# Reordering the first build of a gated delta-rule kernel, and moving three copies from VectorE to ScalarE

## The edit

In the first build the four high matmuls of each of step 0's two gates are issued ahead of the sums of the decays, and the low ones behind them. V is turned without waiting for the taps of q2 and q3, whose banks are others in that build, and k, v and q0 of step 1 are projected behind it, ahead of the first turn of H; ScalarE keeps V and the first taps of k and v of step 1 ahead of the last tanh of step 0. In step 0 VectorE joins W ahead of the first six taps, and ScalarE takes the exponentials of step 0's decay rows earlier. In all steps V is kept by ScalarE in two instructions, with the factor 0.5 taken into kk, and in the first chunks O and the state are copied by ScalarE.

```diff
--- before.py
+++ after.py
@@ -483,7 +483,8 @@
                         was_build = chain
                     if k < 0:
                         break
-                    if FILL[k] in kinds(was_chain, was_build):
+                    own = was_chain is None and was_build == 0 and FILL[k] in ("q2", "q3")
+                    if FILL[k] in kinds(was_chain, was_build) and not own:
                         for signal, step, n in consumed(FILL[k], was_chain, was_build):
                             if step is not None:
                                 signal.wait(pe, step, n)
@@ -510,13 +511,17 @@
                     last = mm(bank[:, 0:B * XW], lhsT=w, rhs=x, start=n == 0, stop=n == len(parts) - 1)
                 last.then_inc(proj_ready.sem, 1)
 
-            def project_gate(step, b):
+            def project_gate_high(step, b):
 
                 c, bank = chunk(step), gate_bank(step, b)
                 wg_hi_done.wait(pe, group(step), 1)
                 parts = [(x[:, c, k, b, HALO:], wg_hi[:, k]) for x in (xb_hi, xb_lo) for k in range(KT)]
                 for n, (x, w) in enumerate(parts):
                     mm(bank[:], lhsT=x, rhs=w, start=n == 0, stop=False)
+
+            def project_gate_low(step, b):
+
+                c, bank = chunk(step), gate_bank(step, b)
                 wg_lo_done.wait(pe, group(step), 1)
                 for k in range(KT):
                     last = mm(bank[:], lhsT=xb_hi[:, c, k, b, HALO:], rhs=wg_lo[:, k], start=False, stop=k == KT - 1)
@@ -661,8 +666,6 @@
 
                 def turn_kv(tile, i, signal):
 
-                    if chain is None and tile == "V":
-                        taps_done.wait(pe, build, 6)
                     bank = claim(tile, chain, build)
                     for b in range(B):
                         last = pe.transpose(bank[:, b * P:(b + 1) * P], kvT[bp_][:, i, b], ident)
@@ -707,10 +710,13 @@
                     pe.wait_ge(su["z"], 1)
                     for b in range(B):
                         broadcast_rows(b)
+                    coef_done.wait(pe, 0, 1)
+                    project_gate_high(0, 0)
+                    taps_done.wait(pe, 0, TILES - 1)
+                    project_gate_high(0, 1)
                     sum_decays()
-                    project_gate(0, 0)
-                    taps_done.wait(pe, 0, TILES - 1)
-                    project_gate(0, 1)
+                    project_gate_low(0, 0)
+                    project_gate_low(0, 1)
                 if run:
                     turn_h(2, chain)
                 if run and build is not None:
@@ -757,7 +763,8 @@
                         turn_x1(1)
                     for b in range(B if chain else 0):
                         claim(f"g{b}", chain, build)
-                        project_gate(chain, b)
+                        project_gate_high(chain, b)
+                        project_gate_low(chain, b)
                     for b in range(B if keeps_state(chain) else 0):
 
                         qs_done.wait(pe, chain, b + 1)
@@ -781,11 +788,11 @@
                     project("v", nxt, build)
                 if finish:
                     project_out(last_step, 0)
-                if nxt is not None and chain == 0:
+                if nxt is not None and chain is None:
                     project("q0", nxt, build)
                 if build is not None:
                     turn_h(0, build)
-                if nxt is not None and chain != 0:
+                if nxt is not None and run:
                     project("q0", nxt, build)
                 if build is not None:
                     join_y(0, build)
@@ -899,7 +906,9 @@
                 m = CH.index(tile)
                 proj_ready.wait(act, step, m + 1)
                 if tile == "k":
-                    silu_done.wait(act, step - 1, 3)
+                    silu_done.wait(act, step - 1, 3 if step > 1 else 1)
+                elif tile == "q0" and step == 1:
+                    silu_done.wait(act, 0, 3)
                 view = conv_bank(tile, step)[:, 0:B * XW].rearrange("p (b t) -> p b t", b=B)
                 fn(conv[:, m], view[:, :, HALO:XW], ACT.Copy, scale=w_conv[:, group(step) * TILES + m, TAPS - 1:TAPS])\
                     .then_inc(tap0_done.sem, 1)
@@ -921,6 +930,15 @@
                 spread_ready.wait(act, step, b + 1)
                 sub_done.wait(act, step - 1, 6)
                 fn(coef[:, b], e_bank(step, b)[:, 0:coef.shape[2]], ACT.Copy).then_inc(coef_done.sem, 1)
+
+            def keep_v(step):
+
+                sk_done.wait(act, step, 1)
+                v_turned.wait(act, step, 1)
+                for b in range(B):
+                    last = fn(v_tok[step % 2][:, b], fill[FILL.index("V") % 3][:, b * P:(b + 1) * P], ACT.Copy,
+                              scale=kk[:, 3, b:b + 1])
+                last.then_inc(v_done.sem, 1)
 
             def high_wg(j):
 
@@ -983,6 +1001,9 @@
                 tanh(qT[0][:, 0:2], 2, 2, 0)
                 for b in range(B):
                     gate_tanh(0, b, gate_bank(0, b))
+                keep_v(0)
+                tap0("k", 1)
+                tap0("v", 1)
                 tanh(qT[0][:, 2:4], 4, 2, 0)
 
             def square_o(step, b):
@@ -1051,7 +1072,7 @@
                         last = fn(bank[:, h * P:(h + 1) * P], bank[:, h * P:(h + 1) * P], ACT.Square, accum_out=qss[:, b, h:h + 1])
                     last.then_inc(qss_done.sem, 1)
 
-                if build is not None:
+                if build is not None and build > 1:
                     tap0("k", build)
                     tap0("v", build)
                 if run:
@@ -1067,6 +1088,8 @@
                         ff_high(1)
                     if finish:
                         square_o(last_step, 1)
+                if chain == 0:
+                    exp_rows(0, 0, 1)
                 if build is not None:
                     tap0("q0", build)
                 if build is not None:
@@ -1097,8 +1120,6 @@
                     copy_ht(1)
                 if build is not None:
                     tap0("q3", build)
-                if chain == 0:
-                    exp_rows(0, 0, 1)
                 if build is not None:
                     tanh(qT[bp_][:, 0:2], 2, 2, build)
                     for b in range(B):
@@ -1154,8 +1175,20 @@
                             sv = state[:, b, h * D:(h + 1) * D]
                             last = fn(sv, sv, ACT.Copy, scale=tcol(T_ETOT, c, b, j, h))
                         last.then_inc(sp_done.sem, 1)
-                if build is not None:
+                if run and build is not None:
                     exp_rows(build, 1)
+                if run and not stateful(chain):
+                    for b in range(B):
+
+                        supd_ready.wait(act, chain, b + 1)
+                        fn(state[:, b], bankY[b][:], ACT.Copy).then_inc(s_done.sem, 1)
+                    for b in range(B):
+                        pd_ready.wait(act, chain, b + 1)
+                        og_done.wait(act, last_step, b + 1)
+                        fn(O[:, b], bankH[b][:].rearrange("p (h t) -> p h t", h=GRP), ACT.Copy).then_inc(o_done.sem, 1)
+                if run and build is not None:
+                    keep_v(build)
+
             def w_high(step):
 
                 ld_w.wait(act, group(step), 16)
@@ -1330,13 +1363,6 @@
                         else:
                             ts(flat(W2[HALF:])[:, i:B * GRP:2], y[HALF:, 0:B * P].rearrange("p (a m) -> p a m", m=HALF), -1.0, None, ALU.mult)                                .then_inc(w_done.sem, 1)
 
-                def keep_v():
-
-                    sk_done.wait(dve, build, 1)
-                    v_turned.wait(dve, build, 1)
-                    stt(out=v_tok[bp_][:], in0=fill[FILL.index("V") % 3][:, 0:B * P].rearrange("p (b t) -> p b t", b=B), scalar=0.5,
-                        in1=kk[:, 3].unsqueeze(2).broadcast_to([P, B, P]), op0=ALU.mult, op1=ALU.mult).then_inc(v_done.sem, 1)
-
                 def substitute(first, end):
 
                     for t in range(first, end):
@@ -1351,9 +1377,11 @@
                                 .then_inc(z_done.sem, 1)
 
                 taken = [0]
+                if chain == 0:
+                    join_w(0)
                 if build is not None:
                     taps(6)
-                if run:
+                if run and chain:
                     join_w(0)
                 if run and build is not None:
                     taps(1)
@@ -1389,7 +1417,7 @@
                     kk_chain.wait(dve, build, 1)
                     nc.vector.tensor_reduce(kk[:, 0], gsel[:], AX.X, ALU.add).then_inc(kk_chain.sem, 1)
                     kk_chain.wait(dve, build, 2)
-                    ts(kk[:, 1], kk[:, 0], EPS_K, None, ALU.add).then_inc(kk_chain.sem, 1)
+                    ts(kk[:, 1], kk[:, 0], 0.25, 0.25 * EPS_K, ALU.mult, ALU.add).then_inc(kk_chain.sem, 1)
                     kk_chain.wait(dve, build, 3)
```

(22 more changed lines are left out.)

## The program it belongs to

```python
qkv = causal_dwconv_silu(x @ qkv_w.T, conv_w)      # 4 taps
q, k = l2norm(q) * DK ** -0.5, l2norm(k)
alpha = exp(log_sigmoid(x @ gk_w.T) / 16)
beta = sigmoid(x @ b_w.T)

def step(Sstate, inp):                             # scanned over the sequence
    q_t, k_t, v_t, a_t, b_t = inp
    Sstate = Sstate * a_t[..., None, None]
    delta = (v_t - einsum('bhk,bhkv->bhv', k_t, Sstate)) * b_t[..., None]
    Sstate = Sstate + einsum('bhk,bhv->bhkv', k_t, delta)
    return Sstate, einsum('bhk,bhkv->bhv', q_t, Sstate)

o = o * rsqrt(mean(o * o) + EPS) * out_norm_w * silu(x @ g_w.T)
x = layernorm(x + o @ o_w.T)
x = layernorm(x + (silu(x @ w_gate.T) * (x @ w_up.T)) @ w_down.T)
```

## Baseline

| what | value |
|---|---|
| time, median of 3 runs (lowest to highest) | 619.73 us (619.51 to 621.94) |
| profiled execution, its own time | 619.47 us |
| its span | 617.7 us |
| TensorE matmuls busy | 571.0 us, 92% |
| VectorE busy | 528.4 us, 86% |
| ScalarE busy | 444.9 us, 72% |
| GpSimd busy | 317.4 us, 51% |
| chain that ended last | TensorE 56%, VectorE 33%, ScalarE 4%, issue 4% |

### Profiler output for the unedited kernel

One profiled execution on the slowest core, in us unless ns is written; L12 is line 12 of the kernel. 1 busy time (PEld: TensorE's weight loads), 2 busy tenths in 40 slices (PEclk: granted clock), 3 DMA queues, 4 the chain that ended last, 5 costly groups with the idle time before them and its releaser, 6 DMA issues.

```text
span 617.7 us, 15587 instructions
## 1 busy us (share of the span) xinstructions
PE 571.0 (92%) x5073; PEld 474.5 (77%) x5073; DVE 528.4 (86%) x2034; ACT 444.9 (72%) x1529; POOL 317.4 (51%) x411
## 2 busy tenths in 40 slices
PE   5767799999989999999899999998999998998995
PEld 5656678787968787879687878796878775998995
DVE  3988979999989998999899989998999988546554
ACT  4537578897777888977778889777788797552331
POOL 3537363757383637573836375738363725243332
PEclk9778889999999999999999999999999999999998
DMA  7432011012111110112111101010101050000000
GB/s 237 149 51 73 4 41 36 7 36 59 36 42 36 42 36 9 34 61 35 42 35 42 36 8 36 9 36 8 36 8 36 10 205 2 1 1 18 3 18 34
DMA packets 15536, 25.43 MB, mean 41 GB/s; under 512 B 4704, under 2 KB 9184, under 8 KB 15072
## 3 DMA queue, kind: packets, MB, share of 16 engines
q1 hardware_dynamic: 15456, 24.44, 14.0%
HBM read 21.75 MB, written 1.11 MB: 37 GB/s over the span
## 4 chain that ended last, share of the span: by engine, by line
PE 56%; DVE 33%; ACT 4%; issue 4%; POOL 1%; DMA 0%; SPq 0%; POOLq 0%; DVEq 0%
PE bank L510 9%; DVE zprod L1346 7%; PE bank L844 7%; DVE zsub L1350 5%; DVE conv L1308 5%; PE bank L541 5%; PE bank L723 4%; PE bank L860 3%; PE bank L659 2%; PE bank L730 2%; DVE R L1431 2%; PE bank L753 2%; PE bank L519 2%; ACT bank L1051 2%; PE bank L650 2%
## 5 line engine op out<-in xcount | busy, mean ns | idle before, releaser
L1308 DVE SCALAR_TENSOR_TENSOR conv<-bank,w_conv,conv 128x256 f32<-128x256 f32 x288 | 125.4, 479 | 15.2 <-ACT conv L904 13.2
L1701 POOL TENSOR_TENSOR HF<-zsub,cst 128x256 f32<-128x256 f32 x32 | 21.6, 695 | 146.8 <-DVE zsub L1350 146.8
L1346 DVE TENSOR_TENSOR zprod<-sub,zsub 128x20 f32<-128x20 f32 (+15 forms) x512 | 85.0, 208 | 0.0
L1350 DVE TENSOR_REDUCE zsub<-zprod 128x4 f32<-128x20 f32 (+15 forms) x512 | 74.8, 188 | 0.0
L510 PE MATMUL bank<-xb_hi,w_hi 128*128 128x262 f32 x192 | 64.8, 337 | 6.2 <-ACT bank L1051 3.7
L904 ACT ACTIVATE conv<-bank,w_conv 128x256 f32<-128x256 f32 x96 | 45.0, 468 | 34.2 <-PE bank L510 32.6
L541 PE MATMUL bank<-wo,OT 128*128 128x256 f32 x256 | 61.6, 385 | 0.0
L1631 POOL TENSOR_TENSOR sub<-coef 128x256 f32<-128x256 f32 (+1 forms) x64 | 58.0, 924 | 0.0
L1672 POOL TENSOR_TENSOR HT<-HF,DT 128x512 f32<-128x512 f32 x32 | 43.3, 1373 | 26.6 <-ACT HF L1042 23.6
L510 PE MATMUL bank<-xb_lo,w_hi 128*128 128x262 f32 x192 | 56.8, 296 | 0.0
L510 PE MATMUL bank<-xb_hi,w_lo 128*128 128x262 f32 x192 | 56.6, 295 | 0.0
(11 more groups left out here) (180 smaller groups left out, 1795.8 us busy)
## 6 DMA issues: line engine op xcount, KB each, us to landing
DT<-cum_rows SPq DMA_DIRECT2D x16, 512.0 KB, 4.8
w_raw<-wqkvT SPq DMA_DIRECT2D x3, 768.0 KB, 4.6
wg_raw<-wgT SPq DMA_DIRECT2D x4, 512.0 KB, 4.1
wo<-owT SPq DMA_DIRECT2D x4, 512.0 KB, 4.0
gx<-gram SPq DMA_DIRECT2D x16, 64.0 KB, 2.1
x_res<-xtok SPq DMA_DIRECT2D x2, 512.0 KB, 6.0
ff_all<-wgateT SPq DMA_DIRECT2D x1, 1024.0 KB, 4.7
ff_all<-wupT SPq DMA_DIRECT2D x1, 1024.0 KB, 6.8
```

Source lines behind the costliest of these rows:

```text
L1308: stt(out=conv[:, m], in0=view[:, :, HALO - i:XW - i], scalar=w_conv[:, bj * TILES + m, TAPS - 1 - i:TAPS - i], in1=conv[:, m], op0=ALU.mu ...
L1346: tt(out=zprod[:, b, :, 0:t + 1], in0=sub[:, b, :, t, 0:t + 1], in1=zsub[:, b, :, 0:t + 1], op=ALU.mult).then_inc(z_prod.sem, 1)
L1350: nc.vector.tensor_reduce(zsub[:, b, :, t + 1], zprod[:, b, :, 0:t + 1], AX.X, ALU.add)\
```

## Timing with the edit

Change in run time: -0.45%.

The changed kernel took 617.82 us (median of 14 runs, 614.80 to 618.85) beside 619.71 us for the kernel before (14 runs): a ratio of 0.9955, 95% interval 0.9941 to 0.9968. That is faster by more than the measurement is uncertain, by 1.9 us where 7.6 us had been forecast, and outside the range of 608.5 to 616.0 us. The 14 runs of the changed kernel fall into two groups, nine from 617.5 to 618.9 us at a mean granted clock of 0.974 to 0.978, and five from 614.8 to 615.1 us at 0.980 to 0.985; the profiled execution (617.95 us) belongs to the first.

A forecast was written before the change was run, and what follows sets the result against it. The prediction took a serial chain of waits between TensorE and VectorE to bound the loop; 3 + 2.4 + 2.2 = 7.6 us, from 619.7 to 612.1 us, 8 times in 10 between 608.5 and 616.0.

The forecast's parts named there:

- First build: First build and step 0: TensorE's work moved into the substitution, 1.2 us, and exponentials into ScalarE's idle, perhaps 2; together about 3 us.
- End of step 0: Between last sum and next taps, V, two O and two state copies go from VectorE to waiting ScalarE; 2.4 us gained.
- Other steps: V's copy of 0.41 us leaves VectorE; in about seven steps the chain passes through it, 2.8 us, of which 2.2 taken.
- The later first chunks: First chunks after step 0: the chain is on TensorE there, so moving the copies to ScalarE brings nothing.
- Its rival, ScalarE as the late engine in all sixteen steps: ScalarE's copies ahead of next first taps cost 0.6 us per step, ending at 621.5 us; slower was given 0.02.

## Afterwards

### Why the prediction was wrong

The forecast was 7.6 us, from 619.7 to 612.1 us; the kernel went to 617.8 us, 1.9 us faster. **The main cause is TensorE's granted clock.** The change left TensorE with longer waits in two places where it was thinly busy: in step 0, from whose start the projections of step 1 were moved away, and ahead of the last step, where ScalarE now copies V first. There it ran at half its clock, 1.2 instead of 2.4 GHz, and most of the gain was given back. With unused products in those gaps, and the waits that place them, and nothing else altered, the changed kernel took 613.3 us (0.9884 of the kernel before, 0.9863 to 0.9906), inside the forecast's range of 608.5 to 616.0 us.

The stretches below are cut, in profiled executions, where GpSimd first writes the spread H of a build, the inverses of the triangular matrix's blocks that the substitution leaves: step n runs from the write of build n to that of build n + 1.

- **First build, forecast 3 us, measured 0.** The forecast moved V's turn and the projections of step 1 off the chain, and took the exponentials out of the wait for q. Both happened, but step 0 took 33.0 us after 33.1. The step that failed is the silent one, that TensorE's other work there would keep its durations. Before, the projections kept TensorE at work as step 0 began, and its clock was at 0.95 from 40 to 45 us and at 1.00 from 45 to 50 us. After, it idled 4.43 us, then 2.74 us, the clock was 0.50 and 0.51 in these two stretches, and the first join of H took 1.92 us instead of 1.12. In all TensorE stood at half clock for 17.1 us of step 0, 8.5 us before. With the gaps of the first build alone filled (615.6 us in all) the clock was 1.0 throughout step 0 and the step took 30.0 us: the 3 us were there. They aren't just a clock above that of the kernel before: with the last step filled too (613.3 us in all) TensorE stood at half for 6.8 us of step 0, and the step took 30.3 us.
- **End of step 0, forecast 2.4 us, measured 3.5: the direction was right, the size is not parted from the clock.** VectorE no longer copies V, O and state ahead of the next taps. Step 1 took 33.6 us before and 30.1 us after, and 31.3 us with the copies alone moved and the old order kept, 2.3 us less than before. That this is close to the forecast is in part luck: TensorE stood at half clock for 10.2 us of step 1 before, for 6.8 us with the copies alone and for 3.4 us in the whole change, and with the new order alone, VectorE still copying, step 1 gained 1.3 us, also at 3.4 us of half clock.
- **Other steps, forecast 2.2 us, measured 1.6: the mechanism was right and the term too large.** Steps 2 to 14 took 400.5 us after 402.1. With the copies alone they also took 400.5, and with the new order alone 402.0, so all of it is the copies. The forecast let seven steps gain 0.3 us each, from a copy of 0.41 us; those seven, 2, 3, 6, 7, 10, 11 and 13, gained from 0 to 0.35 us, 1.6 us in sum. The later first chunks, for which nothing had been forecast, changed by +0.25, 0.00 and -0.03 us.
- **The last step, forecast nothing, measured a loss of 3.1 us.** From the last spread H to the end took 116.7 us after 113.6. The forecast's sum left this stretch out. Its rival, ScalarE as the late engine in all sixteen steps and 621.5 us, did not come true in the loop. But ahead of the last step, where no next projection fills the gap, ScalarE's copy of V came before the turned H, and TensorE idled 2.07 us instead of 1.25. Then two products ran at half clock, 3.68 and 3.40 us instead of 1.99 each. With that copy moved behind the turned H (616.8 us in all) the idle was 1.58 us and the first of them was back at 1.99 us; the second was not. With the gaps around the last step filled both were, the last stretch took 114.0 us, and all runs lay between 615.1 and 615.9 us: 2.7 of the 3.1 us are the clock.
- **The sum.** In the profiled executions: 0.5 us later at build 0, nothing in step 0, 3.5 us gained in step 1, 1.6 in the other steps, 3.1 lost at the end, which is the 1.5 us between the spans of 617.7 and 616.2 us. The 0.5 us at the start go with products of the logits, in code that the change leaves alone, which took 5.16 us after 2.76.

What stays open: why the second slow product of the last step, that of q and k, is slow in every profile in which the earlier steps are shortened and the last step is not filled. It was slow also (3.24 us) in the profile with VectorE copying V as before, where the idle was 1.25 us as ever. No run fills the gaps of the kernel before, so what a kept clock would have been worth there isn't known. And the five runs of the changed kernel near 614.9 us were not profiled; that they are those without the falls in the last step is argued from their mean clock and from the 3.1 us, not shown.

The Trainium skill, in "TensorE: Matmul & The Clock Gate", Part 1: The HAM clock gate (the "warmup" mystery), says that "the default state is throttled, and activity releases the throttle". The traces agree in the main: with the first build alone filled with work that nothing reads the clock of 35 to 50 us was 1.00, and 0.50 to 0.62 without it; with the last step filled too it was 0.93, 0.73 and 1.00 in the three stretches of 5 us, though the first build held the same work. The same page of the Trainium skill, Loop structure matters more than you think, ties the clock to how the loops order the matmuls. The traces agree: with the copies moved in both, the clock from 40 to 45 us was 0.92 in the old order of step 0 and 0.50 in the new one.

### What to carry to other kernels

Work that is lifted from a waiting stretch of TensorE may have been what kept its clock up: before pricing what follows at the old durations, read the granted clock on both sides and look at what idle time is left there. A copy that is free on a slack engine in the loop has to be priced again in the last iteration, where the work that covered it is missing. Where a gap can't be closed, unused products that fit into it can be worth their place: here 4.5 us (617.8 to 613.3), while products about twice as long as the gaps of the last step left the kernel at 618.2 us.

### What the runs showed of the hardware

The same products of the logits, in code that the change does not touch, took 2.76 us in the profile of the kernel before and 5.16 us in that of the changed one, since the clock first rose ahead of them in the one (at 9.8 us) and behind them in the other (at 19.2 us). The matmuls of the projections around them show the two levels, 0.42 us each at half clock and 0.28 us at full. TensorE's timelines, before and after:

```profile
9.43 0.42 PE L510 MATMUL bank<-xb_lo,w_hi 128*128 128x262 f32 x1
9.65 0.34 PE L510 MATMUL bank<-xb_hi,w_lo 128*128 128x262 f32 x1
9.83 2.76 PE L801 MATMUL bank<-w_gb,x_T 128*128 128x32 f32 x24
```

```profile
9.90 5.16 PE L808 MATMUL bank<-w_gb,x_T 128*128 128x32 f32 x24
...
18.70 0.42 PE L511 MATMUL bank<-xb_hi,w_lo 128*128 128x262 f32 x1
...
19.28 0.28 PE L511 MATMUL bank<-xb_hi,w_lo 128*128 128x262 f32 x1
```

The granted clock of the profile reads 1.00 ahead of the first rise in both, because the traces hold no record of the clock before it; a mean clock counts that stretch as full.

The Trainium skill says in "TensorE: Matmul & The Clock Gate", Part 1: The HAM clock gate (the "warmup" mystery), that the point at which the clock rises varies from run to run. The traces agree: over the ten profiles of this case, one of each kernel and all with the same code there, the first rise lies between 9.8 and 11.0 us in seven and between 18.1 and 19.2 us in three. Build 0 ends at 35.3 to 35.7 us in the seven and at 35.9 to 36.0 us in the three.

That the unused products with 128x128 f32 operands leave two records each (34 for 17 products, 3.96 us) had not been expected either.
